# Edge-count planes for blocks of 8 nodes with tile-keyed one-hots, two one-hots on GpSimd, and root weights prepared ahead

### What is the reference?

```python
def _rgcn_conv(x, src, dst, etype, W, root, b):
    seg = dst * num_rel + etype
    sums = jax.ops.segment_sum(x[src], seg, num_segments=num_nodes * num_rel)
    cnt = jax.ops.segment_sum(jnp.ones((src.shape[0],), dtype=x.dtype), seg, num_segments=num_nodes * num_rel)
    mean = (sums / jnp.maximum(cnt, 1.0)[:, None]).reshape(num_nodes, num_rel, -1)
    return jnp.einsum('nri,rio->no', mean, W) + x @ root + b
h = jax.nn.relu(_rgcn_conv(x, src, dst, edge_type, W1, root1, b1))
out = _rgcn_conv(h, src, dst, edge_type, W2, root2, b2)
```

### What does the change do?

A block now has 8 targets and 3 groups of 128 edges (480 groups in place of 400). The edge's place within its tile of 128 sources is one one-hot (128 columns), the tile, relation and node together are the key of a second (640 columns), tile and node of a third (80 columns). VectorE makes the second, GpSimd the first and the third. TensorE multiplies the first with the others, in three products for each group. In-degrees, self loops and the no-edge mask are made within the counting, so that the two phases after it run only in the other case. 161 block starts are counted, 86 by VectorE and 75 by ScalarE. The first root's f16 parts are made during the counting, the second's at the end of the first convolution.

```diff
@@ edges_phase
+            def _(act):
+                for i, b in enumerate(range(ON_DVE, SMALL_BLOCKS + 1)):
...
+                    act.activation(signs[0:rows, b % 2, :], ends[0:rows, :], ACT.Sign, bias=bounds[0:rows, b:b + 1],
+                                   scale=-1.0, accum_out=below[0:rows, b:b + 1]).then_inc(signed, 1)
-                for b in range(BLOCKS + 1):
+                for b in range(ON_DVE):
@@ adjacency_phase
+        GROUPS, HOT, BATCH = 3, 6, 8
@@ gpsimd
-                                pool.tensor_scalar(hot_column[:, (j * EC + c) % NHOT, KEYS:COLS], ids[:, k, KEYS:COLS],
-                                                   rec[:, j % NREC, c, 2:3], None, ALU.is_equal)\
-                                    .then_inc(column_made, 1)
+                    def after(q):
...
+                        pool.tensor_tensor(stage_all[:, k, q, :], stage_all[:, k, q, :], ident[:, :], ALU.add)\
+                            .then_inc(looped, 1)
...
+                        pool.tensor_scalar(none[:, k, :, :], stage_all[:, k, :, :], 0.0, None, ALU.is_equal)\
+                            .then_inc(none_made, 1)
...
+                        if n >= HOT:
+                            pool.wait_ge(products, n - HOT + 1)
+                        pool.tensor_scalar(hot_source[:, n % HOT, :], ids[:, 0:P], mine[:, 0:1], None, ALU.is_equal)
+                        pool.tensor_scalar(hot_all[:, n % HOT, :], ids[:, 0:NT * SMALL], mine[:, 2:3], None, ALU.is_equal)\
+                            .then_inc(pool_made, 1)
@@ vector
-                                v.tensor_scalar(hot_column[:, (j * EC + c) % NHOT, 0:KEYS], ids[:, j % 2, 0:KEYS],
-                                                rec[:, j % NREC, c, 1:2], None, ALU.is_equal)
-                                v.tensor_scalar(hot_source[:, (j * EC + c) % NHOT, :], source_ids[:, :],
-                                                rec[:, j % NREC, c, 0:1], None, ALU.is_equal)\
+                            v.tensor_scalar(hot_key[:, n % HOT, :], ids[:, :], mine[:, 1:2], None, ALU.is_equal)\
+                                .then_inc(hot_made, 1)
@@ tensor
-                                count_products(pe, acc[j % 2], hot_source[:, slot, :], hot_column[:, slot, :],
-                                               ones, c == 0).then_inc(products_done, 1)
+                            pe.wait_ge(hot_made, n + 1)
+                            pe.wait_ge(pool_made, n + 1)
+                            to, hot = acc[:, b % SETS, :, :], hot_source[:, n % HOT, :]
+                            w = HALF * SMALL_KEYS
+                            pe.matmul(to[:, 0, 0:w], hot, hot_key[:, n % HOT, 0:w], start=c == 0, stop=c == GROUPS - 1)
+                            pe.matmul(to[:, 1, 0:w], hot, hot_key[:, n % HOT, w:2 * w], start=c == 0, stop=False,
+                                      skip_group_check=True)
+                            pe.matmul(to[:, 1, w:w + NT * SMALL], hot, hot_all[:, n % HOT, :], start=False,
+                                      stop=c == GROUPS - 1, skip_group_check=True).then_inc(products, 1)
@@ scalar
+                        for j in range(2):
+                            act.activation(stage[:, k, j * HALF:(j + 1) * HALF, :, at],
+                                           acc[:, b % SETS, j, 0:w].rearrange("p (m r n) -> p m r n", r=R, n=SMALL), ACT.Copy)
+                        act.activation(stage_all[:, k, :, at],
+                                       acc[:, b % SETS, 1, w:w + NT * SMALL].rearrange("p (m n) -> p m n", n=SMALL), ACT.Copy)\
+                            .then_inc(staged, 1)
@@ rgcn_phase
-                find_most(0)
                 means(0, 0, 0, (0, 1, 2, 3, 4, 5), None)
-                make_scale(0, 0)
-                weight(0, 0)
...
                 planes = relations(v, body)
+                if next_root is not None:
+                    find_most(planes)
                 for i in range(2 * CHUNKS[-1][1]):
-                    add(planes, NC - 1, i, R % 2)
+                    add(planes, NC - 1, i, (k0 + R) % 2)
+                    if i == 1 and next_root is not None:
+                        make_scale(planes, (k0 + 1 + R) % 2)
+                    if i == 2 and next_root is not None:
+                        weight(planes, (k0 + 1 + R) % 2)
```

More of the change, by code:

```diff
@@ L38 @@
 KEY = 2048
+SMALL = 8
+SMALL_BLOCKS = NP // SMALL
+SMALL_KEYS = R * SMALL
+SMALL_STEP = 1024
+SMALL_GROUP = 3 * P
 BPG = P // NODES_PER_BLOCK
 assert E % ER == 0 and E // ER < P and N < KEY and ALL_GROUPS * GROUP <= EP
+assert NT * SMALL_KEYS <= SMALL_STEP and E + SMALL_GROUP <= EP
 class Phase:
@@ L98, in edges_phase @@
         nxt = ph.sb("next", [P, ER], I32)
+        low = ph.sb("low", [P, 2, ER], I32)
         fl = ph.sb("float", [P, 3, ER])
+        flow = ph.sb("low_float", [P, 2, ER])
+        high = ph.sb("high", [P, 2, ER])
+        base = ph.sb("base", [P, 2, ER])
         nfl = ph.sb("nextf", [P, ER])
         rec = ph.sb("rec", [P, ER, 4])
-        below = ph.sb("below", [P, BLOCKS + 2])
+        whole = ph.sb("whole", [P, ER, 4])
+        below = ph.sb("below", [P, SMALL_BLOCKS + 2])
+        bounds = ph.sb("bounds", [P, SMALL_BLOCKS + 1])
         junk = ph.sb("junk", [P, 2, ER], F16)
+        signs = ph.sb("signs", [P, 2, ER], F16)
         ends = ph.sb("ends", [P, ER], F16)
         ones = ph.sb("ones", [P, P])
-        row = ph.sb("row", [1, BLOCKS + 2])
-        width = ph.sb("width", [1, BLOCKS])
+        row = ph.sb("row", [1, SMALL_BLOCKS + 2])
+        width = ph.sb("width", [1, SMALL_BLOCKS])
         few = ph.sb("few", [1, 8])
-        total = ph.ps("total", [P, BLOCKS + 2])
-        loaded, zeroed, dve, summed, stored = (ph.sem(x) for x in ("loaded", "zeroed", "dve", "summed", "stored"))
-        ready = ph.sem("records")
+        total = ph.ps("total", [P, SMALL_BLOCKS + 2])
+        loaded, zeroed, dve, summed, stored, ready, ends_made, bounds_made, signed, counted = (ph.sem(x) for x in (
+            "loaded", "zeroed", "dve", "summed", "stored", "records", "ends", "bounds", "signed", "counted"))
         with nc.Block() as block:
@@ L135, in _ @@
                 v.wait_ge(loaded, 80)
+                s.wait()
+                v.tensor_copy(ends[0:rows, :], raw[0:rows, 1, :]).then_inc(ends_made, 1)
                 s.done(v.tensor_copy(fl[0:rows, :, :], raw[0:rows, :, :]))
-                s.done(v.tensor_copy(ends[0:rows, :], raw[0:rows, 1, :]))
+                s.done(v.tensor_scalar(low[0:rows, 0, :], raw[0:rows, 0, :], P - 1, None, ALU.bitwise_and))
+                s.done(v.tensor_scalar(low[0:rows, 1, :], raw[0:rows, 1, :], SMALL - 1, None, ALU.bitwise_and))
@@ L138, in _ @@
                 s.done(v.tensor_copy(nfl[0:rows, :], nxt[0:rows, :]))
                 s.wait()
[L140 to L143, removed]
-                for b in range(BLOCKS + 1):
+                s.done(v.tensor_copy(flow[0:rows, :, :], low[0:rows, :, :]))
@@ new lines, in _ @@
+                s.wait()
+                s.done(v.tensor_tensor(high[0:rows, :, :], fl[0:rows, 0:2, :], flow[0:rows, :, :], ALU.subtract))
+                s.done(v.tensor_copy(rec[0:rows, :, 0], flow[0:rows, 0, :]))
+                s.wait()
+                s.done(v.scalar_tensor_tensor(out=base[0:rows, 0, :], in0=high[0:rows, 1, :], scalar=float(SMALL_STEP // SMALL),
+                                              in1=flow[0:rows, 1, :], op0=ALU.mult, op1=ALU.add))
+                s.wait()
@@ new lines, in _ @@
+                s.done(v.scalar_tensor_tensor(out=base[0:rows, 1, :], in0=high[0:rows, 0, :], scalar=SMALL_KEYS / P,
+                                              in1=base[0:rows, 0, :], op0=ALU.mult, op1=ALU.add))
+                s.done(v.scalar_tensor_tensor(out=rec[0:rows, :, 2], in0=high[0:rows, 0, :], scalar=SMALL / P,
+                                              in1=base[0:rows, 0, :], op0=ALU.mult, op1=ALU.add))
+                s.wait()
+                v.scalar_tensor_tensor(out=rec[0:rows, :, 1], in0=fl[0:rows, 2, :], scalar=float(SMALL),
+                                       in1=base[0:rows, 1, :], op0=ALU.mult, op1=ALU.add).then_inc(ready, 1)
@@ L227, in make_ids, with adjacency_phase @@
     s.wait()
-def adjacency_phase(nc, edge_dram, starts, flag, c_dram, ctot_dram, counts):
+def adjacency_phase(nc, edge_dram, starts, flag, ident, ident_h, c_dram, ctot_dram, no_edge_dram, inv_dram, root, ready,
+                    most_dram):
     with Phase(nc, "adj") as ph:
[L234 to L254, removed]
@@ new lines, in adjacency_phase @@
+        relation = ph.sb("relation", [P, R, R], F16)
+        stage = ph.sb("stage", [P, 2, NT, R, P], F16)
+        stage_all = ph.sb("stage_all", [P, 2, NT, P])
+        none = ph.sb("none", [P, 2, NT, P], F16)
+        none_turned = ph.sb("none_turned", [P, 2, NP])
+        least = ph.sb("least", [R, NP])
+        inverse = ph.sb("inverse", [R, NP])
+        acc = ph.ps("acc", [P, SETS, 2, 512])
```

(195 more changed lines are left out.)

372 lines of the change are left out of this document (206 added, 166 removed).

### What does the profiler show before the change?

How to read it: one execution, slowest core, us unless ns; L and a number is a source line. 1 busy time by engine, 2 the same in 40 slices (tenths; PEclk the granted TensorE clock), 3 DMA queues, 4 the chain that set the end, 5 groups by cost and what they waited for, 6 DMA issues and landing times. The chain is left out here.

```text
span 4982.6 us, 76359 instructions
## 1 busy us (share of the span) xinstructions
PE 4170.4 (84%) x28815; PEld 2872.3 (58%) x28815; DVE 2378.6 (48%) x4230; ACT 1127.5 (23%) x2397; POOL 513.9 (10%) x724
## 2 busy tenths in 40 slices
PE   4775299999999499999999799598559828879998
PEld 4775255555555255555555588247426517767777
DVE  7664533333333443333333345467743572347774
ACT  2332211111111111111111121114312311117773
POOL 4664000000000000000000000000100030012220
PEclk9887599999999699999999899799779957989999
DMA  1334411111111122111111100335323232322312
GB/s 40 84 83 120 150 47 51 52 51 52 52 52 30 66 56 53 52 51 52 51 51 30 54 29 10 140 91 180 118 83 96 67 108 69 129 64 65 86 44 86
DMA packets 326364, 354.36 MB, mean 71 GB/s; under 512 B 165781, under 2 KB 269143, under 8 KB 325890
## 3 DMA queue, kind: packets, MB, share of 16 engines
q1 hardware_dynamic: 191182, 262.19, 18.2%
q10 hardware_dynamic: 124308, 34.54, 3.2%
q0 software_dynamic: 10528, 52.71, 3.2%
HBM read 271.82 MB, written 77.42 MB: 70 GB/s over the span
## 5 line engine op out<-in xcount | busy, mean ns | idle before, releaser
L827 PE MATMUL rgcn_sums<-rgcn_counts,x_part 128*128 128x512 f16 (+1 forms) x5760 | 1022.3, 339 | 5.9 <-issue 5.9
L827 PEld LDWEIGHTS rgcn_sums<-rgcn_counts,x_part 128*128 128x128 f16 x5760 | 560.9, 98 | 459.2 <-issue 8.2
L799 PE MATMUL rgcn_prod<-rgcn_w_hi,rgcn_m_hi 128*128 128x384 f16 x2160 | 707.7, 328 | 22.1 <-issue 14.6
L799 PE MATMUL rgcn_prod<-rgcn_w_lo,rgcn_m_hi 128*128 128x384 f16 x2160 | 707.4, 328 | 0.0
L799 PE MATMUL rgcn_prod<-rgcn_w_hi,rgcn_m_lo 128*128 128x384 f16 x2160 | 707.2, 327 | 0.0
L857 ACT ACTIVATE rgcn_m_hi<-rgcn_mean 128x512 f16<-128x512 f32 (+1 forms) x324 | 172.7, 551 | 1772.5 <-DVE rgcn_mean L891 1632.5
L902 DVE SCALAR_TENSOR_TENSOR rows<-rgcn_prod,rgcn_unscale,rows 128x384 f32<-128x384 f32 x360 | 221.9, 616 | 576.7 <-PE rgcn_prod L799 576.7
L891 DVE TENSOR_TENSOR rgcn_mean<-rgcn_sums,rgcn_inv 128x512 f32<-128x512 f32 (+1 forms) x288 | 161.0, 587 | 672.0 <-PE rgcn_sums L827 662.0
L205 PE MATMUL adj_acc<-adj_hot_column,adj_hot_source 128*128 128x144 f16 x4000 | 308.0, 238 | 97.9 <-ACT adj_count L361 74.5
L205 PEld LDWEIGHTS adj_acc<-adj_hot_column,adj_hot_source 128*128 128x128 f16 x4000 | 288.0, 104 | 102.9 <-issue 90.4
L799 PEld LDWEIGHTS rgcn_prod<-rgcn_w_hi,rgcn_m_hi 128*128 128x128 f16 x2160 | 212.2, 98 | 165.1 <-issue 17.6
(11 more groups left out here) (405 smaller groups left out, 7021.1 us busy)
## 6 DMA issues: line engine op xcount, KB each, us to landing
rgcn_counts<-edge_counts SPq DMA_DIRECT2D x320, 128.0 KB, 2.1
rgcn_w_raw<-L_gnn_W POOLq DMA_DIRECT2D x16, 2304.0 KB, 9.2
edge_counts<-adj_stage ACTq DMA_DIRECT2D x80, 320.0 KB
agg_counts<-all_counts SPq DMA_DIRECT2D x80, 320.0 KB, 2.9
proj_none<-no_edge SPq DMA_DIRECT2D x20, 640.0 KB, 4.9
experts_raw<-L_ffn_W SPq DMA_DIRECT2D x8, 1152.0 KB, 5.6
rgcn_counts<-edge_counts SPq DMA_DIRECT2D x160, 56.5 KB, 1.8
rgcn_inv<-inverse_degrees POOLq DMA_DIRECT2D x32, 256.0 KB, 3.6
```

The source lines that it names most:

```text
L799: last = pe.matmul(prod[h][:, 0:HD], a[k][:, f, at], b[w_k][:, f, half(h)], start=f == 0 and b is w_hi and a is m_hi, stop=f == KB - 1 and ...
L827: last = pe.matmul(sums[f][:, 0:width(c)], part[:, s, f * P:(f + 1) * P], counts[:, s % CS, 0:width(c)], start=s == 0 and part is x_hi, st ...
```

### How long did it take before?

| what | value |
|---|---|
| time, median of 3 runs | 4983.01 us (4982.25 to 4986.0) |
| profiled execution, time and span | 4984.2 us, 4982.6 us |
| busy share PE, DVE, ACT, POOL | 84%, 48%, 23%, 10% |
| 0 to 56 us, edges: DVE busy | 39.81 us |
| 56 to 479 us, counting: PE, DVE, ACT, POOL busy | 309.02, 282.86, 149.37, 263.70 us; granted clock 0.85 |
| 490 to 575 us, loops and norm: PE, DVE, ACT busy | 23.05, 35.63, 21.92 us |
| GpSimd, 128x144 f32 addition (L296) | 508 ns each |
| GpSimd, first 5 compares of 16 columns, from 56.24 us | 3.26 us together |
| ScalarE, 128x384 eviction (L358) and 48-column one (L360) | 459 and 234 ns each |
| norm phase begins; first root matmul of the first convolution | 533.8 us; 611.3 us |

### Faster or slower?

Run time went up by 2.5%.

The changed kernel took 5110.1 us (median of 4 runs, 5108.14 to 5114.91), against 4984.51 us before, measured beside it: a ratio of 1.0254, with a 95% interval from 1.0236 to 1.0271. It is slower by 2.5%. The profiled execution had a span of 5107.9 us, 125.3 us more than that of before.

What follows compares the result with a forecast made beforehand. The prediction took GpSimd's compares to pace the counting. Gains of 9 us (earlier norm), 28 us (first root) and 20 us (second root) summed to 57 us, giving 4926 us, between 4850 and 5020.

Steps and rivals of the forecast that it cites:

- the new bound: In the counting, the pace was to move from TensorE to GpSimd, at an estimated 0.86 us for a group.
- when undisturbed: GpSimd's compares of 128 and 80 columns in the counting should take 0.4 us each without VectorE's interference.
- start of the counting: Edges phase and first batch of records were to start the counting some 7 us later, at 63 us.
- the two compares with their waits: GpSimd's compares in the counting, with part of the interference: 0.86 us for each of 480 groups, 413 us.
- GpSimd's other work within the counting: Mask, loops and the root's low part on GpSimd were to add 27 us, making 440 us with the compares.
- last product to the start of the norm: After the counting, the last stores and the passed phases were to add 22 us; norm begins near 525 us.
- gain from both roots: First root's preparation leaves the path, about 28 us; the second, prepared in the first convolution's tail, gains some 20 us.
- The interference: VectorE's one-hots slow GpSimd's compares in the counting; part of it was allowed for in 0.86 us for a group.
- VectorE's 640-column compare: One per group in the counting, priced at about 0.3 us, by half of the 568 ns for 1280 columns.
- strongest way to the slower side: Compares stay at 682 ns, 1.36 us a group, 650 us of counting, kernel near 5130 us; slower by over 0.2%: 0.19.
- the step that in-degrees, loops and mask leave the stretch behind the counting: Phases after the counting are taken into it; the norm was to begin 9 us sooner, the counting itself not paying.
- Products of half the columns: TensorE's products in each counting group were to have 720 columns, less than half of 1584.

### Why was the prediction wrong?

The prediction said 4926 us, 57 us faster; the kernel took 5110.1 us, 125.6 us slower. Its range from 4850 to 5020 did not hold it.

**The main cause: GpSimd's compares cost by the column, and the price per column was left out.** The prediction named GpSimd as the new bound, rightly: it was busy for 591 of the counting's 603 us. It then priced the two compares, of 128 and 80 columns, at 0.4 us each "when undisturbed", not far above the 313 ns that was the least of a 16-column one. This is the step that failed: they took 595 and 474 ns at the least, and two groups that nothing disturbed started 1.04 us apart in place of 0.8. With the 128-column compare given back to VectorE, and nothing else changed, the counting was 262 us shorter and the kernel took 4845.9 us, faster than before the change. With that compare cut to 16 columns it fell from 681 to 316 ns at the median and the kernel to 4978.35 us. The three widths give 273 ns for an instruction and 2.52 ns for a column. GpSimd's mask fits this line from afar: its 1280 columns took 3.44 us, and the line gives 3.50 us. The kernel before had held a warning: its GpSimd addition of 144 columns, another operation, took 508 ns.

**How the miss adds up.** 57 us of gain were forecast, and the profiled executions show 125.3 us of loss, a miss of 182.3 us. By the marks of the traces, in us:

| term | forecast | measured | missed by |
|---|---|---|---|
| start of the counting | 63 | 70.7 | 7.7 |
| the two compares with their waits | 413 (0.86 us for a group) | 558.3 (1.16 us) | 145.3 |
| GpSimd's other work within the counting | 27 | 45.5 | 18.5 |
| last product to the start of the norm | 22 | 29.4 | 7.4 |
| gain from both roots | 48 | 42.4 | 5.6 |
| everything else | 0 | -2.3 | -2.3 |

Of the 145.3 us some 115 are the column price (0.24 us for each of 480 groups, the difference between 1.04 and 0.8). The other 30 are waits of GpSimd, 17.0 us over all groups, and interference beyond the 0.06 us for a group that the forecast allowed.

The Trainium skill, GPSIMD Engine Reference, section "Engine selection", says that GpSimd runs one-input operations at roughly line rate, and the same page's section "Specifications" gives a clock of 1.2 GHz; an estimate by it, at one column for each cycle, would be 0.83 ns for a column. The runs here do not agree: a one-input compare took 2.52 ns for each, and the measurement decides.

**The interference was put about right in the forecast, and far too high in its rival.** The forecast's 0.86 us for a group held 0.06 us of it, 29 us in all. With VectorE's 640-column compare cut to 64 columns most of it went, and the counting became 36.5 us shorter. In the kernel before, the 16-column compare took 682 ns at the median, 313 at the least, beside a VectorE that was busy for 281 of 397 us, mostly with 1280-column one-hots. The prediction's strongest way to the slower side kept those 682 ns for both compares and came to 5130 us. That is near the measured time by luck: the 681 ns that the 128-column compare took at the median here were 595 of its own and only 86 of waiting, and the 80-column one took 478.

**The work folded into the counting.** Mask, self loops and the root's low part were put at 27 us of GpSimd. They took 34.4 + 5.3 + 9.7 = 49.4 us, the last mask and addition, 4 us of them, after the last product. The prediction doesn't divide its 27 us; the mask alone is more than that, at 3.44 us for 1280 columns.

**Start and tail.** The counting was to start 7 us later and did so 13.7 us later; VectorE waits 12.3 us for the first batch of eight record loads, and the first compares stand behind it. Last stores and passed phases were put at 22 us and took 29.4. Against the 79.4 us of before that is still a gain of 50.0 us: the step that in-degrees, loops and mask leave the stretch behind the counting holds by the traces. They don't come free, since mask and loops now take 39.7 us of the engine that sets the pace.

**The roots.** The first was to save 28 us and saved 30.0. The second was to save 20: 26.0 us less within its convolution, against 13.6 us more in the first one, where its scale and parts now stand in the tail, so 12.4. Its first product comes 12.5 us after the first matmul in place of 46.6, a gain of 34.1. Of these 8.1 are given back in what follows: VectorE now reaches the adding of the bias before the bias has landed and waits 10.6 us for that transfer, and TensorE then waits 15.3 us for VectorE. No run was made with the roots alone, nor with an earlier load of the bias; these are differences of marks in two traces.

**VectorE and TensorE.** VectorE's 640-column compare was put at 0.3 us and took 0.386 at the median. Products of half the columns did leave TensorE with less to do, but that showed only when GpSimd no longer set the pace: in the counting TensorE was busy 399.6 us after the change and 266.7 us with the source compare on VectorE, for the same products.

### What carries over to other kernels?

Before work is moved to GpSimd, price it by its columns: find two widths of the same operation in the trace, or take the line measured here, 273 ns and 2.5 ns a column for a one-input compare, against VectorE's 233 ns for 128 columns of f16 at the least (in the run with both small one-hots on VectorE). One width gives no slope. A least time far below the median at that width may be a neighbour's interference, which may leave with the change: 16 columns took 682 ns at the median beside VectorE's 1280-column one-hots and 316 ns beside its 640-column ones. Let GpSimd have just so much that it ends with VectorE: here 80 columns of a group were worth 33.5 us, and 128 more cost about 260 us.

### What did the runs show of the hardware?

- VectorE and GpSimd hold each other up. A one-hot of VectorE that takes 0.37 to 0.39 us took up to 3.57 us, and in the run with the 128-column compare on VectorE that compare, 0.24 us at the least, took up to 3.48 us. In the first mask of the kernel after, VectorE's one-hot starts 0.05 us behind the mask and ends 0.18 us behind it:

```profile
143.16 3.44 POOL L370 TENSOR_SCALAR adj_none<-adj_stage_all 128x1280 f16<-128x1280 f32 x1
143.21 3.57 DVE L419 TENSOR_SCALAR adj_hot_key<-adj_ids,adj_own 128x640 f16<-128x640 f16 x1
```

The page SBUF — State Buffer of the Trainium skill, section "Who interferes with whom", says that a VectorE instruction in one of its two-port modes and one of GpSimd cannot hold the shared pair of ports together: who issues first has it for the whole instruction, and the other fully blocks. This pair of rows agrees with it. Beside GpSimd's short compares the same one-hot was held up little: 386 ns at the median against 373 at the least, though GpSimd was busy for 591 of 603 us.

```profile
L419 DVE TENSOR_SCALAR adj_hot_key<-adj_ids,adj_own x480: 373/386/3568, 68.9 to 668.4; 128x640 f16<-128x640 f16 x160
```

- TensorE's granted clock was lower where it was fed more slowly, with the same products each time: 0.62 over the counting with a group every 1.26 us (the kernel after), 0.75 at 1.00 us (the 128-column compare cut to 16), 0.87 at 0.78 us (both small one-hots on VectorE), 0.92 at 0.71 us (one of them on VectorE). The clock has two levels (1.2 and 2.4 GHz), and these are means over them. A busy time read where the lower level is frequent overstates what TensorE needs once the feeder is faster: 0.83 us for a group (399.6 us over 480) in the kernel after, 0.56 us (266.7 us over 480) at the fastest pace.
